# Causal latent attention on one core: rotary pairs exchanged by DMA instead of by a second projection

## The chip, the cores and the metric

The kernel runs on one core of a Trainium2 chip. Times are microseconds (us) of device time for the whole program. A core has TensorE (PE, with its weight loads PEld), VectorE (DVE), ScalarE (ACT), GpSimd (POOL) and SyncE (SP), which here only issues DMAs. Each engine works through its own instructions in order and waits on semaphores that the others raise.

## The reference

The program is a block of three stages: half a feed-forward layer with routed experts, an attention layer, and the same feed-forward layer again. The change touches the attention alone. For 16 sequences of 512 tokens with 256 channels and 16 heads of 16:

```python
q, k, v = heads(layernorm(x) @ c_attn_w.T + c_attn_b)          # (16, 16 heads, 512, 16)
q_lat = q @ q2l_w.T + q2l_b                                    # latents of 32 per head
k_lat = k @ kv2l_w.T + kv2l_b
v_lat = v @ kv2l_w.T + kv2l_b
q_lat = q_lat * cos + rotate_half(q_lat) * sin                 # rotate_half: (x0, x1) -> (-x1, x0)
k_lat = k_lat * cos + rotate_half(k_lat) * sin
q_for_k = q_lat @ wqk_w.T + wqk_b
att = softmax(causal(q_for_k @ k_lat.T * 32 ** -0.5))
y = (att @ v_lat) @ l2o_w.T + l2o_b                            # then joined, @ cproj_w.T + cproj_b
```

## The kernel before

**Quarters and slots.** The attention goes through 64 quarters: a quarter `q` is four heads of one sequence (batch `q // 4`, quarter `c = q % 4` of it). Four heads of 32 latents fill the 128 partitions, and the 512 tokens are the columns. A quarter is cut into 11 slots `s`, one for each bank of scores (`BANKS`). In every slot PE first makes a bank of scores of quarter `q` (`scores`, line 1306), in some slots it multiplies probabilities by values (`weighted`, line 1317), and then it fills the PSUM banks that `ring_slot(q, s)` lists (`fill`). Tables written by hand (`MAX_AT`, `LATENT_AT`, `BATCH_AT`) say which items stand in which slot. The ring has five banks, used one after the other: the item that comes five later waits until ACT or DVE has taken the earlier one.

**Ring items.** `max` fills (11 in a quarter, for a quarter one or two ahead) make scores that DVE reduces to row maxima (line 1553); the first of a quarter, `("max", k, 0)` in slot 4, waits until all 12 DMAs of that quarter's stacks have landed. `latk_s`, `latk` and `latq` are projections of the normed input, each six products of 512 columns (line 1272: a weight and the input are each split into a high and a low float32r part, three products for each half of the channels). `qk` multiplies the rotated query by Wqk in float32 (lines 1275 and 1276). `mt` and `o` are transposes; `xT`, `yT`, `proj` and `v` come twice in each sequence.

**Rotation.** `latk_s` is the key latent with its pairs already swapped, made by a second set of swapped weights. ACT copies it to `rot_ks` (line 1383), POOL multiplies it by the sine (line 1462), DVE multiplies `latk` by the cosine (line 1568), POOL adds the two (line 1467, `k_add`). ACT rounds the sum to the high part (line 1403, `k_hi`) and POOL makes the low part (line 1472, `k_lo`). The query isn't swapped at all: DVE multiplies `latq` by the cosine and by a swapped sine (lines 1564, 1565), and two products, with Wqk and with a swapped Wqk, add up in PSUM. ACT takes the high part of the result (line 1397, `q_hi`), DVE the low part (line 1545, `q_lo`).

**SP's queue.** For every quarter SP issues, in this order: two DMAs `shift` (line 1201), which carry the maxima of the next quarter; after a wait for `k_lo` and `q_lo` of quarter `q + AHEAD` (`AHEAD` is 3), twelve DMAs `stack` (line 1194), which put the split parts of four heads one above the other, SBUF to SBUF; and, for `c == 3`, the output, the residual and the next input of a sequence (`keep_out` line 1210, `load_res` line 1206, `load_x` line 1171). `load_res` waits until the output has landed.

Of the kernel before, what the change touches and what calls it, by code (L numbers as in the profile page):

```python
# [564 lines left out]
def ffn_routed(nc, tag, acc, xtab, cumtab, cend_dram, a):  # L565
# [3 lines left out]
    with ExitStack() as ctx:  # L569
# [76 lines left out]
        with nc.Block() as block:  # L646
# [372 lines left out]
BY_SCALAR = ("latk_s", "v", "yT")  # L1019
LATE = ("qk", "xT")  # L1020
# [13 lines left out]
def attention(nc, tag, src, dst, a):  # L1034
    scale = float(np.float32(L ** -0.5))
    FR = mybir.dt.float32r
    with ExitStack() as ctx:
# [13 lines left out]
        lk_hi = sb("lk_hi", [P, CC, 2, HC, P], FR)  # L1051
        lk_lo = sb("lk_lo", [P, CC, 2, HC, P], FR)
        qk_w = sb("qk_w", [P, 2, P])
        cols = sb("cols", [P, 9])
        lbias = sb("lbias", [P, 3, HC])
        cos = sb("cos", [P, BLK])
        sin = sb("sin", [P, BLK])
        sin_q = sb("sin_q", [P, BLK])
# [10 lines left out]
        xT_lo = sb("xT_lo", [P, CC, BLK], FR)  # L1069
        rot_ks = sb("rot_ks", [P, BLK])  # L1070
# [3 lines left out]
        rot_qs = sb("rot_qs", [P, BLK])  # L1074
        K_HI, K_LO, Q_HI, Q_LO = range(4)
# [26 lines left out]
        latk_w = spare0[:, 2 * P:6 * P].rearrange("p (a b n) -> p a b n", a=2, b=2)  # L1102
# [33 lines left out]
        k_hi_ready = sem("k_hi_ready")  # L1136
        k_rotated = sem("k_rotated")
# [7 lines left out]
        N_CONST = 20  # L1145
# [19 lines left out]
        with nc.Block() as block:  # L1165

            @block.sync
            def _(sp):
# [6 lines left out]
                for dst_, s in ((ident[:], a["ident"]), (wq_rows, a["wq_rows"]), (wk_rows, a["wk_rows"]),  # L1175
                                (latq_w, a["latq"]), (latk_w, a["latk"]), (cols[:], a["cols"]),
                                (cos[:], a["cos"]), (sin[:], a["sin"]), (sin_q[:], a["sin_q"]), (qk_w[:], a["qkw"]),
# [35 lines left out]
                for q in range(FIRST_QUARTER, LAST_QUARTER + 1):  # L1213
# [3 lines left out]
                    if in_quarter(q + AHEAD):  # L1217
                        stack(q + AHEAD)
# [4 lines left out]
                    if c == 3 and 2 <= i + 3 < BATCH:  # L1223
                        load_x(i + 3)
# [3 lines left out]
            def _(pe):  # L1228
                def fill(item):
# [6 lines left out]
                    if kind == "qk":  # L1236
                        wait_taken(pe, ("latq", k, 0))
                    if kind == "latk_s" and k % HC == 0:
# [24 lines left out]
                    elif kind in ("latq", "latk", "latk_s"):  # L1263
                        c = k % HC
                        for h in range(CC):
                            if kind == "latq":
                                w_hi, w_lo = lq_hi[:, h, c, :], lq_lo[:, h, c, :]
                            else:
                                swapped = int(kind == "latk_s")
                                w_hi, w_lo = lk_hi[:, h, swapped, c, :], lk_lo[:, h, swapped, c, :]  # L1270
# [56 lines left out]
                for h in range(CC):  # L1327
                    if h == 1:
                        pe.wait_ge(set_up, 1)
                    for swapped in range(2):  # L1330
                        for c in range(HC):
                            last = pe.matmul(ring[2 * (1 - h) + swapped][:, c * P:(c + 1) * P],
                                             wk_rows[:, c // 2, h * P:(h + 1) * P], latk_w[:, c % 2, swapped, :],
                                             start=True, stop=True)
                    last.then_inc(set_mm, 1)
                for j in range(3):
                    for c in range(HC):
                        pe.matmul(ring[4][:, j * HC + c:j * HC + c + 1],
                                  latq_w[:, c % 2, :] if j == 0 else latk_w[:, c % 2, j - 1, :],
                                  cols[:, c // 2 + (0 if j == 0 else CC):c // 2 + (0 if j == 0 else CC) + 1],  # L1340
                                  start=True, stop=True)
                pe.matmul(ring[4][:, P:2 * P], kv8, l2o8, start=True, stop=True).then_inc(set_mm, 1)
                pe.wait_ge(set_up, 2)
# [8 lines left out]
                pe.wait_ge(set_up, 3)  # L1352
# [3 lines left out]
                pe.wait_ge(set_up, 4)  # L1356
# [3 lines left out]
                pe.wait_ge(set_up, 5)  # L1360
# [11 lines left out]
            def _(act):  # L1372
# [51 lines left out]
                for h in range(CC):  # L1424
                    act.wait_ge(set_mm, 2 + h)
                    for swapped in range(2):
                        last = act.activation(lk_hi[:, h, swapped, :, :].rearrange("p c n -> p (c n)"),
                                              ring[2 * (1 - h) + swapped][:], ACT.Copy)
                    last.then_inc(held_hi, 1)

                for q, s in all_slots():
# [8 lines left out]
                    if s == 10 and q % HC == 1 and 1 <= q // HC + 2 < BATCH:  # L1440
# [3 lines left out]
            def _(pool):  # L1444
# [15 lines left out]
                def k_sin(q):  # L1460
                    wait_taken(pool, ("latk_s", q, 0))
# [33 lines left out]
                pool.wait_ge(set_up, 5)  # L1495

                for q, s in all_slots():
                    if s in SELECT_AT and in_quarter(q - SELECT_AT[s][0]):
                        select(q - SELECT_AT[s][0], SELECT_AT[s][1])
                    if in_quarter(q + AHEAD):  # L1500
                        if s == 1:
                            k_sin(q + AHEAD)
                        elif s == 2:
# [4 lines left out]
                    if c == 3 and s in (3, 6, 7, 9) and 1 <= i + 2 < BATCH:  # L1508
                        ln_apply(i + 2, [(3, 6, 7, 9).index(s)])
# [4 lines left out]
            def _(dve):  # L1514
# [18 lines left out]

                def take(item):
# [7 lines left out]
                    if kind == "qk":  # L1542
# [3 lines left out]
                                                 ALU.add, ALU.subtract).then_inc(dve_taken, 1)  # L1546
                        return
# [14 lines left out]
                    elif kind == "latq":  # L1562
                        bias = lbias[:, 0, k % HC:k % HC + 1]
                        dve.scalar_tensor_tensor(rot_qc[:], w[:], bias, cos[:], ALU.add, ALU.mult)
                        dve.scalar_tensor_tensor(rot_qs[:], w[:], bias, sin_q[:], ALU.add, ALU.mult).then_inc(dve_taken, 1)
                    elif kind == "latk":
                        need(dve, k_rotated, k)
# [161 lines left out]
```

## Time and profile before

| | us |
|---|---|
| median of three runs (3756.32 to 3759.13) | 3758.89 |
| the profiled execution | 3754.21 |
| its span, first to last instruction | 3752.1 |
| attention's quarters in that span, about | 1297 to 2486 |

The profile is of one execution. Its matmul durations overlap, since a matmul starts before the one ahead of it has ended; what a product costs PE is the distance from its start to the next start. "DMA landing" is the time from the start of an issue to the raising of its semaphore.

### The profile page before, as it was taken

The page shows a single profiled execution, that of the slowest core. Times are in us where ns is not written, and L with a number is a line of the kernel's source. Part 1 is how long each engine was busy: PE and PEld are TensorE (multiplying, and loading weights), DVE is VectorE, ACT ScalarE, POOL GpSimd, SP SyncE. Part 2 cuts the span into 40 slices and gives each one's busy share as a digit, 9 for nine tenths or more (in the row PEclk, how much of TensorE's full clock was granted, in tenths as well). Part 3 has the DMA queues.
Part 4 walks back from the last instruction along what each step waited for, and adds up shares of the span by engine and source line. Part 5 has one row for each costly group of instructions (what it writes and reads, how often), then busy time and mean ns, then how long its engine had stood idle before and what let it go on. Part 6 is the DMA issues. An engine that isn't in the chain of part 4 may idle for free. (4 is left out here: it accounts for less than half of the span.)

```text
span 3752.1 us, 59008 instructions
## 1 busy us (share of the span) xinstructions
PE 3510.4 (94%) x21600; PEld 2954.6 (79%) x21600; DVE 1778.0 (47%) x5946; ACT 1215.2 (32%) x2096; POOL 1262.0 (34%) x1331
## 2 busy tenths in 40 slices
PE   7999969999999689999999999969999959999998
PEld 6888859999999556666666666648888859999998
DVE  5555522332232266776777677645555423332232
ACT  3333311111111145555555554533333201111111
POOL 0000014555554334444444444410000035555553
PEclk9999979999999799999999999979999979999999
DMA  3222238788887244444444544432222167788884
GB/s 120 81 79 75 70 109 293 246 269 264 267 266 254 52 108 109 108 112 110 120 103 106 126 109 103 110 110 76 76 76 77 58 239 263 252 269 262 266 267 145
DMA packets 250702, 581.61 MB, mean 155 GB/s; under 512 B 51744, under 2 KB 174816, under 8 KB 233312
## 3 DMA queue, kind: packets, MB, share of 16 engines
q1 hardware_dynamic: 213088, 520.73, 43.2%
q0 software_dynamic: 37376, 57.71, 8.2%
q8 instruction: 149, 2.44, 0.3%
q14 instruction: 89, 0.73, 0.1%
HBM read 404.61 MB, written 71.99 MB: 127 GB/s over the span
## 5 line engine op out<-in xcount | busy, mean ns | idle before, releaser
L762 PE MATMUL r_up<-r_xT,r_w 128*128 128x160 f32 x6144 | 876.4, 301 | 7.8 <-DVE r_hT L920 6.6
L762 PEld LDWEIGHTS r_up<-r_xT,r_w 128*128 128x128 f32 x6144 | 852.6, 192 | 10.2 <-issue 9.1
L1553 DVE CUSTOM_DVE_ANT_0 at_ring<-at_ring,at_mask 128x512 f32<-128x512 f32 (+3 forms) x1024 | 484.5, 510 | 227.6 <-PE at_ring L1255 226.9
L920 DVE TENSOR_TENSOR r_hT<-r_up,r_silu 128x480 f32<-128x480 f32 x256 | 168.0, 657 | 872.3 <-ACT r_silu L827 872.3
L1411 ACT ACTIVATE at_prob<-at_score 128x512 f32<-128x512 f32 (+1 forms) x704 | 382.3, 557 | 235.3 <-PE at_score L1306 230.1
L772 PE MATMUL r_down<-r_hT,r_w 128*128 128x160 f32 x3072 | 440.6, 300 | 6.0 <-DVE r_hT L920 2.0
L772 PEld LDWEIGHTS r_down<-r_hT,r_w 128*128 128x128 f32 x3072 | 423.3, 190 | 12.8 <-issue 12.8
L827 ACT ACTIVATE r_silu<-r_up 128x480 f32<-128x480 f32 x256 | 146.0, 570 | 777.9 <-PE r_up L762 777.9
L686 POOL MEMSET r_unused<- 128x3 f32 x2 | 0.2, 105 | 1043.8 <-POOLq L224 1043.8
L341 PE MATMUL d_down<-d_w,d_hT 128*128 128x256 f32 x1536 | 339.9, 381 | 0.0
L1306 PE MATMUL at_score<-at_stacks 98*128 98x512 f32 (+3 forms) x1024 | 324.7, 369 | 13.6 <-ACT at_prob L1411 13.6
L341 PEld LDWEIGHTS d_down<-d_w,d_hT 128*128 128x128 f32 x1536 | 289.5, 190 | 42.4
L1255 PE MATMUL at_ring<-at_stacks 96*128 96x512 f32 (+3 forms) x1024 | 296.2, 352 | 20.4 <-DMA at_stacks<-at_parts 19.8
L328 PE MATMUL d_up<-d_xT_hi,d_w_hi 128*128 128x512 f32 x768 | 310.4, 404 | 4.3 <-DVE d_hT L507 2.6
L1255 PEld LDWEIGHTS at_ring<-at_stacks 96*128 96x128 f32 x1024 | 174.6, 192 | 177.3 <-DVE at_negmax L1553 79.0
L328 PE MATMUL d_up<-d_xT_hi,d_w_lo 128*128 128x512 f32 x768 | 301.0, 392 | 0.0
L328 PE MATMUL d_up<-d_xT_lo,d_w_hi 128*128 128x512 f32 x768 | 300.7, 392 | 0.0
L507 DVE TENSOR_TENSOR d_hT<-d_up,d_silu 128x512 f32<-128x512 f32 x192 | 132.2, 689 | 294.5 <-ACT d_silu L389 294.0
L1477 POOL TENSOR_SCALAR_AFFINE_SELECT at_prob<-at_prob 128x512 f32<-128x512 f32 x256 | 162.0, 636 | 300.7 <-ACT at_prob L1411 299.5
L684 POOL TENSOR_TENSOR r_unused<-r_unused 128x1 f32<-128x1 f32 x192 | 51.4, 268 | 561.6 <-issue 397.0
L1306 PEld LDWEIGHTS at_score<-at_stacks 98*128 98x128 f32 x1024 | 172.0, 190 | 58.3 <-ACT at_prob L1411 28.5
L389 ACT ACTIVATE d_silu<-d_up 128x512 f32<-128x512 f32 x192 | 114.8, 598 | 288.8 <-PE d_up L328 262.5
(199 smaller groups left out, 5464.9 us busy)
## 6 DMA issues: line engine op xcount, KB each, us to landing
r_w<-in_experts SPq DMA_DIRECT2D x128, 2304.0 KB, 10.0
at_stacks<-at_parts SPq DMA_DIRECT2D x768, 128.0 KB, 2.4
xtab<-d_xln SPq DMA_DIRECT2D x32, 512.0 KB, 3.4
d_xin<-in_x SPq DMA_DIRECT2D x16, 512.0 KB, 5.4
d_xres<-in_x SPq DMA_DIRECT2D x16, 512.0 KB, 4.6
x<-d_xout SPq DMA_DIRECT2D x16, 512.0 KB, 3.0
at_xin<-x SPq DMA_DIRECT2D x16, 512.0 KB, 5.1
at_xres<-x SPq DMA_DIRECT2D x16, 512.0 KB, 4.0
```

The costliest lines, as they stand in the source:

```text
L328: last = pe.matmul(dst[:], w[:, c, o:o + P], x[b.odd][:, c, :], start=(c == 0 and x is xT_hi and w is w1_hi), stop=(c == CC - 1 and w is w ...
L341: last = pe.matmul(down[q][:, (t % 2) * C:(t % 2 + 1) * C], hT[b.odd][:, f, t * P:(t + 1) * P], w2[:, f, :], start=(f == 0), stop=(f == FC ...
L507: dve.tensor_tensor(hT[b.odd][:, f, :], up1[f % 2][:], silu[f % 2][:], ALU.mult)\
L762: last = pe.matmul(dst[:, j * CAP:(j + 1) * CAP], w1[k][:, c, o:o + P], xT[:, c, k, :], start=(c == 0), stop=(c == CC - 1))
L772: last = pe.matmul(down[:, c * CAP:(c + 1) * CAP], w2[k][:, f, c * P:(c + 1) * P], hT[k % 2][:, f, :], start=(f == 0), stop=(f == FC - 1))
L827: act.activation(silu[s][:], up2[s][:, 0:HF * CAP], ACT.Silu).then_inc(silu_ready, 1)
L920: dve.tensor_tensor(hT[k % 2][:, s * HF:(s + 1) * HF, :], up1[s][:, 0:HF * CAP].rearrange("p (f n) -> p f n", f=HF), silu[s][:].rearrange( ...
L1255: last = pe.matmul(w[:, j * width:(j + 1) * width], stacks[k % HC][0:STACK, 1, h, t * P:(t + 1) * P], stacks[k % HC][0:STACK, 0, h, 0:widt ...
L1306: last = pe.matmul(score[n % 2][:, j * W[kt]:(j + 1) * W[kt]], st_[:, 0, h, kt * P:(kt + 1) * P], st_[:, 1, h, kt * P:BLK], start=True, st ...
L1411: act.activation(prob[kt][:, heads[0]:heads[0] + len(heads), :].rearrange("p h n -> p (h n)"), score[n % 2][:, 0:len(heads) * W[kt]], ACT. ...
L1477: pool.affine_select(prob[kt][:, :, 0:P], prob[kt][:, :, 0:P], [[0, 4], [1, P]], ALU.is_ge, 0.0, base=0, channel_multiplier=-1).then_inc(s ...
L1553: last = dve.tensor_tensor_reduce(w[:, j * width:(j + 1) * width], w[:, j * width:(j + 1) * width], mask[:, BLK - width:BLK], -1.0, 3.0e38 ...
```

## The change

The second key projection and its weights go, and so does the second product with Wqk. Both latents are now made unswapped; ACT writes them with their bias to `lat_k` and `lat_q` (SBUF), and SP copies each to `rot_ks` and `rot_qs` with neighbouring partitions exchanged, in two DMAs of 64 rows each. POOL multiplies both copies by the sine (`q_sin` is new), DVE adds the query's halves (`q_add` is new), and `qk` is one product. The latents are made a quarter earlier (`AHEAD + 1`), `latk` and `latq` move to slots 6 and 7, `qk` from slot 6 to slot 4, the items of a sequence to slots 0 and 1. Of the twelve stack DMAs six now stand ahead of the swaps and six behind them. The ring keeps its five banks and the scores their two.

```diff
-LATENT_AT = {0: "latk_s", 1: "latk", 3: "latq", 6: "qk"}
-BATCH_AT = {(0, 8): ("xT", 0, 1), (0, 9): ("xT", 1, 1), (1, 2): ("yT", 0, -1), (1, 3): ("yT", 1, -1),
-            (2, 8): ("proj", 0, -1), (2, 9): ("proj", 1, -1), (3, 8): ("v", 0, 1), (3, 9): ("v", 1, 1)}
+LATENT_AT = {6: ("latk", AHEAD + 1), 7: ("latq", AHEAD + 1), 4: ("qk", AHEAD)}
+BATCH_AT = {(0, 0): ("xT", 0, 1), (0, 1): ("xT", 1, 1), (1, 0): ("yT", 0, -1), (1, 1): ("yT", 1, -1),
+            (2, 0): ("proj", 0, -1), (2, 1): ("proj", 1, -1), (3, 0): ("v", 0, 1), (3, 1): ("v", 1, 1)}
...
-                def stack(q):
-                    sp.wait_ge(k_lo_ready, q + 1)
-                    wait_taken(sp, ("qk", q, 0))
-                    need(sp, score_ready, NB * (q - HC + 1))
-                    for h in range(4):
+                def swap_pairs(q):
+                    for ready, swapped, x, y in ((lat_k_ready, k_swapped, lat_k, rot_ks),
+                                                 (lat_q_ready, q_swapped, lat_q, rot_qs)):
+                        sp.wait_ge(ready, q + 1)
+                        need(sp, k_rotated if x is lat_k else q_rotated, q)
+                        for odd in range(2):
+                            sp.dma_start(y[odd:P:2, :], x[1 - odd:P:2, :]).then_inc(swapped, 16)
+
+                def stack(q, heads):
+                    if 0 in heads:
+                        sp.wait_ge(k_lo_ready, q + 1)
+                        wait_taken(sp, ("qk", q, 0))
+                        need(sp, score_ready, NB * (q - HC + 1))
+                    for h in heads:
...
                     if in_quarter(q + AHEAD):
-                        stack(q + AHEAD)
+                        stack(q + AHEAD, (0, 1))
+                    if in_quarter(q + AHEAD + 1):
+                        swap_pairs(q + AHEAD + 1)
+                    if in_quarter(q + AHEAD):
+                        stack(q + AHEAD, (2, 3))
                     if c == 3 and in_batch(i - 1):
                         keep_out(i - 1)
                     if c == 3 and in_batch(i):
                         load_res(i)
-                    if c == 3 and 2 <= i + 3 < BATCH:
+                    if c == 2 and 2 <= i + 3 < BATCH:
                         load_x(i + 3)
...
                     elif kind == "qk":
-                        pe.matmul(w[:], qk_w[:, 0, :], rot_qc[:], start=True, stop=False)
-                        last = pe.matmul(w[:], qk_w[:, 1, :], rot_qs[:], start=False, stop=True)
+                        last = pe.matmul(w[:], qk_w[:], rot_q[:], start=True, stop=True)
...
-                    if kind == "latk_s":
-                        need(act, k_rotated, k)
+                    if kind == "latk":
+                        need(act, k_swapped, 32 * k)
                         wait_filled(act, item)
-                        act.activation(rot_ks[:], w[:], ACT.Identity, bias=lbias[:, 2, k % HC:k % HC + 1])\
-                           .then_inc(act_taken, 1)
+                        act.activation(lat_k[:], w[:], ACT.Identity, bias=lbias[:, 1, k % HC:k % HC + 1])\
+                           .then_inc(lat_k_ready, 1)
+                    elif kind == "latq":
+                        need(act, q_swapped, 32 * k)
+                        wait_filled(act, item)
+                        act.activation(lat_q[:], w[:], ACT.Identity, bias=lbias[:, 0, k % HC:k % HC + 1])\
+                           .then_inc(lat_q_ready, 1)
...
+                def q_sin(q):
+                    pool.wait_ge(q_swapped, 32 * (q + 1))
+                    pool.tensor_tensor(rot_qs[:], rot_qs[:], sin[:], ALU.mult).then_inc(q_sin_ready, 1)
...
                         if s == 1:
+                            q_sin(q + AHEAD)
+                        elif s == 2:
                             k_sin(q + AHEAD)
-                        elif s == 2:
+                        elif s == 3:
                             k_add(q + AHEAD)
...
+                def q_add(q):
+                    dve.wait_ge(q_sin_ready, q + 1)
+                    if q >= 1:
+                        wait_filled(dve, ("qk", q - 1, 0))
+                    wait_taken(dve, ("latq", q, 0))
+                    dve.tensor_tensor(rot_q[:], rot_qc[:], rot_qs[:], ALU.add).then_inc(q_rotated, 1)
...
                     for item in vector_slot(q, s):
                         take(item)
+                    if s == 2 and in_quarter(q + AHEAD):
+                        q_add(q + AHEAD)
```

On PE, in the middle of the attention, slots 3 to 7 of a quarter stood as follows before (`lq_hi` is a query weight, `at_negmax` the transpose `mt`, the first 128x512 line of L1255 the `max` fill that waits for the stacks):

```order
L1306 MATMUL at_score<-at_stacks 128x384
L1255 MATMUL at_ring<-at_stacks 128x512
L1306 MATMUL at_score<-at_stacks 128x384
L1255 MATMUL at_ring<-at_stacks 128x128 x4
L1286 MATMUL at_ring<-at_ident,at_o 128x128 x4
L1306 MATMUL at_score<-at_stacks 128x384
L1317 MATMUL at_obank<-at_prob,at_v 32x512 x4
L1255 MATMUL at_ring<-at_stacks 128x512
L1275 MATMUL at_ring<-at_rot_qc,at_qk_w 128x512
L1276 MATMUL at_ring<-at_rot_qs,at_qk_w 128x512
```

The same place on PE after the change:

```order
L1323 MATMUL at_score<-at_stacks 128x384
L1276 MATMUL at_ring<-at_stacks 128x512
L1293 MATMUL at_ring<-at_rot_q,at_qk_w 128x512
L1323 MATMUL at_score<-at_stacks 128x384
L1276 MATMUL at_ring<-at_stacks 128x128 x4
L1303 MATMUL at_ring<-at_ident,at_o 128x128 x4
L1323 MATMUL at_score<-at_stacks 128x384
L1334 MATMUL at_obank<-at_prob,at_v 32x512 x4
L1276 MATMUL at_ring<-at_stacks 128x512
L1290 MATMUL at_ring<-at_xT_hi,at_lk_hi 128x512
```

The product with Wqk now follows directly on the fill that waits for the stacks, and the key latent (the first of its six products is the last row) stands where Wqk stood.

SP's queue over two quarters before:

```order
L1201 DMA at_stacks<-at_m_both 1x16x128 x2
L1194 DMA at_stacks<-at_parts 32x2x512 x12
L1201 DMA at_stacks<-at_m_both 1x16x128 x2
L1194 DMA at_stacks<-at_parts 32x2x512 x12
L1206 DMA at_xres<-x 128x4x256
```

SP's queue over two quarters after:

```order
L1218 DMA at_stacks<-at_m_both 1x16x128 x2
L1211 DMA at_stacks<-at_parts 32x2x512 x6
L1201 DMA at_rot_ks<-at_lat_k 64x512 x2
L1201 DMA at_rot_qs<-at_lat_q 64x512 x2
L1211 DMA at_stacks<-at_parts 32x2x512 x6
L1218 DMA at_stacks<-at_m_both 1x16x128 x2
L1211 DMA at_stacks<-at_parts 32x2x512 x6
L1201 DMA at_rot_ks<-at_lat_k 64x512 x2
L1201 DMA at_rot_qs<-at_lat_q 64x512 x2
L1211 DMA at_stacks<-at_parts 32x2x512 x6
```

Four swaps of the following quarter's latents now stand inside each quarter's twelve stacks.

## Rows read from the trace of the kernel before

**Rows 1.** Busy time by stretch: a sequence (four quarters), and a stream of stacks.

```profile
core 0: us, PE busy (x) PEld busy (x) DVE busy (x) ACT busy (x) POOL busy (x), PEclk, DMA share, GB/s
1880.40:1951.90 71.50, 69.52 (x422) 47.23 (x421) 51.00 (x180) 37.68 (x70) 32.71 (x34) 1.00 0.47 112
...
1953.80:1963.50 9.70, 9.11 (x57) 5.78 (x56) 6.98 (x28) 6.95 (x11) 3.67 (x4) 1.00 0.71 162
```

**Rows 2.** Line 1397 (`q_hi`, once a quarter): duration ns, first and last start.

```profile
L1397 ACT ACTIVATE at_parts<-at_ring,at_cols x64: 687/688/690, 1310.2 to 2434.7; 128x512 fp32r<-128x512 f32 x64
```

**Rows 3.** PE's waits for stacks in the attention: total us, times, longest.

```profile
PE at_ring L1255 <- DMA at_stacks<-at_parts: 8.8, 9, 2.7
```

**Rows 4.** Around the last stacks, in order of time: PE [idle before], SP, PE.

```profile
2429.93 0.41 PE L1255 MATMUL at_ring<-at_stacks 96*128 96x512 f32 x1
...
2436.67 7.72 SPq L1194 DMA_DIRECT2D at_stacks<-at_parts  x12
...
2446.32 0.50 PE L1255 MATMUL at_ring<-at_stacks 96*128 96x512 f32 x1 [2.72 <-DMA at_stacks<-at_parts]
```

**Rows 5.** PE in order of time, one quarter: start us, duration, instruction.

```profile
1903.52 0.40 PE L1272 MATMUL at_ring<-at_xT_hi,at_lk_hi 128*128 128x512 f32 x1
...
1904.92 0.39 PE L1306 MATMUL at_score<-at_stacks 98*128 98x512 f32 x1
...
1910.57 0.40 PE L1255 MATMUL at_ring<-at_stacks 96*128 96x512 f32 x1
1910.81 0.34 PE L1306 MATMUL at_score<-at_stacks 98*128 98x384 f32 x1
1910.98 0.56 PE L1255 MATMUL at_ring<-at_stacks 96*128 96x128 f32 x4
...
1913.44 1.02 PE L1275 MATMUL at_ring<-at_rot_qc,at_qk_w 128*128 128x512 f32 x2
1914.30 1.02 PE L1276 MATMUL at_ring<-at_rot_qs,at_qk_w 128*128 128x512 f32 x2
```

**Rows 6.** DVE in order of time, same quarter: narrow maxima, then `q_lo`.

```profile
1913.02 0.29 DVE L1553 CUSTOM_DVE_ANT_0 at_ring<-at_ring,at_mask 128x128 f32<-128x128 f32 x1
...
1913.98 0.25 DVE L1575 RECIPROCAL at_orec<-at_ring 128x16 f32<-128x16 f32 x1
...
1916.50 0.75 DVE L1545 SCALAR_TENSOR_TENSOR at_parts<-at_ring,at_cols,at_parts 128x512 fp32r<-128x512 f32 x1
```

**Rows 7.** SP's issues in order of time, from the same quarter on.

```profile
1912.42 1.20 SPq L1201 DMA_DIRECT2D at_stacks<-at_m_both  x2
1917.33 8.74 SPq L1194 DMA_DIRECT2D at_stacks<-at_parts  x12
1926.11 0.59 SPq L1210 DMA_DIRECT2D x<-at_xres  x1
1929.48 0.37 SPq L1206 DMA_DIRECT2D at_xres<-x  x1
```

**Rows 8.** Issue ns min/median/max of stacks, their landing, and of a constant.

```profile
L1194 SPq DMA_DIRECT2D at_stacks<-at_parts x768: 585/598/2202, 1311.8 to 2443.8; - x192
...
DMA to landing us min/median/max: 2.3/2.4/4.2
...
L1181 SPq DMA_DIRECT2D at_cos<-in_cos x1: 432/432/432, 1265.1 to 1265.1; - x1
```

**Rows 9.** Groups by line: count, busy us, mean ns, idle before and releaser.

```profile
L1462 POOL TENSOR_TENSOR at_rot_ks<-at_rot_ks,at_sin 128x512 f32<-128x512 f32 x64 | 82.4, 1288 | 250.0 <-ACT at_rot_ks L1383 250.0
L1565 DVE SCALAR_TENSOR_TENSOR at_rot_qs<-at_ring,at_lbias,at_sin_q 128x512 f32<-128x512 f32 x64 | 47.5, 742 | 0.0
L1383 ACT ACTIVATE at_rot_ks<-at_ring,at_lbias 128x512 f32<-128x512 f32 x64 | 43.9, 686 | 70.7 <-PE at_ring L1272 70.7
L1403 ACT ACTIVATE at_parts<-at_rot_k 128x512 fp32r<-128x512 f32 x64 | 40.0, 625 | 9.1 <-POOL at_rot_k L1467 9.1
L1539 DVE TENSOR_TENSOR at_xT_lo<-at_ring,at_xT_hi 128x512 fp32r<-128x512 f32 x32 | 21.9, 685 | 2.0 <-ACT at_xT_hi L1387 2.0
```

More of the change, by code:

```diff
@@ L1005, in ring_slot @@
     out = [("max", q + ahead, n) for ahead, n in MAX_AT.get(s, []) if in_quarter(q + ahead)]
-    if s in LATENT_AT and in_quarter(q + AHEAD):
-        out.append((LATENT_AT[s], q + AHEAD, 0))
+    if s in LATENT_AT and in_quarter(q + LATENT_AT[s][1]):
+        out.append((LATENT_AT[s][0], q + LATENT_AT[s][1], 0))
     if s == 5 and in_quarter(q - 1):
@@ L1016, in ring_slot @@
     return out
-BY_SCALAR = ("latk_s", "v", "yT")
-LATE = ("qk", "xT")
+BY_SCALAR = ("v", "yT")
+LATE = ("qk", "xT", "latk", "latq")
 def vector_slot(q, s):
@@ L1236, in fill @@
                     if kind == "qk":
-                        wait_taken(pe, ("latq", k, 0))
-                    if kind == "latk_s" and k % HC == 0:
+                        pe.wait_ge(q_rotated, k + 1)
+                    if kind == "latk" and k % HC == 0:
                         wait_taken(pe, ("xT", k // HC, 1))
@@ L1262, in fill @@
                             last = pe.transpose(w[:, t * P:(t + 1) * P], xln[:, t, n * P:(n + 1) * P], ident[:])
-                    elif kind in ("latq", "latk", "latk_s"):
+                    elif kind in ("latq", "latk"):
                         c = k % HC
+                        hi, lo = (lq_hi, lq_lo) if kind == "latq" else (lk_hi, lk_lo)
                         for h in range(CC):
[L1266 to L1270, printed above, removed]
+                            w_hi, w_lo = hi[:, h, c, :], lo[:, h, c, :]
                             for j, (lw, x) in enumerate(((w_hi, xT_hi), (w_hi, xT_lo), (w_lo, xT_hi))):
@@ L1327, in _ @@
                 for h in range(CC):
[L1328 to L1336, printed above, removed]
[L1337 to L1340 removed]
+                    for c in range(HC):
+                        last = pe.matmul(ring[2 + h][:, c * P:(c + 1) * P], wk_rows[:, c // 2, h * P:(h + 1) * P],
+                                         latk_w[:, c % 2, :], start=True, stop=True)
+                last.then_inc(set_mm, 1)
+                for j, lat in enumerate((latq_w, latk_w)):
+                    for c in range(HC):
+                        col = c // 2 + j * CC
+                        pe.matmul(ring[4][:, j * HC + c:j * HC + c + 1], lat[:, c % 2, :], cols[:, col:col + 1],
                                   start=True, stop=True)
                 pe.matmul(ring[4][:, P:2 * P], kv8, l2o8, start=True, stop=True).then_inc(set_mm, 1)
[L1343 removed]
+                pe.wait_ge(set_up, 1)
                 for h in range(CC):
@@ L1423, in _ @@
                 act.activation(lq_hi[:, 1, :, :].rearrange("p c n -> p (c n)"), ring[1][:], ACT.Copy).then_inc(held_hi, 1)
[L1424 to L1429, printed above, removed]
+                act.wait_ge(set_mm, 2)
+                act.activation(lk_hi[:, 0, :, :].rearrange("p c n -> p (c n)"), ring[2][:], ACT.Copy)
+                act.activation(lk_hi[:, 1, :, :].rearrange("p c n -> p (c n)"), ring[3][:], ACT.Copy).then_inc(held_hi, 1)
                 for q, s in all_slots():
@@ L1546, in take @@
                                                  ALU.add, ALU.subtract).then_inc(dve_taken, 1)
+                        return
+                    if kind == "latk":
+                        need(dve, k_rotated, k)
+                        dve.wait_ge(lat_k_ready, k + 1)
+                        dve.scalar_tensor_tensor(rot_kc[:], w[:], lbias[:, 1, k % HC:k % HC + 1], cos[:],
+                                                 ALU.add, ALU.mult).then_inc(dve_taken, 1)
+                        return
+                    if kind == "latq":
+                        need(dve, q_rotated, k)
+                        dve.wait_ge(lat_q_ready, k + 1)
+                        dve.scalar_tensor_tensor(rot_qc[:], w[:], lbias[:, 0, k % HC:k % HC + 1], cos[:],
+                                                 ALU.add, ALU.mult).then_inc(dve_taken, 1)
                         return
@@ L1561, in take @@
                         dve.tensor_tensor(m_lo, w[0:4 * TPB, 0:P], m_hi.bitcast(F32), ALU.subtract).then_inc(dve_taken, 1)
[L1562 to L1567, printed above, removed]
-                        dve.scalar_tensor_tensor(rot_kc[:], w[:], lbias[:, 1, k % HC:k % HC + 1], cos[:],
-                                                 ALU.add, ALU.mult).then_inc(dve_taken, 1)
                     elif kind == "o":
@@ L1687, in laid_out @@
                 rows = slice(64 * half + HD * h, 64 * half + HD * (h + 1))
[L1688 to L1690 removed]
+                lat[rows, half, L * h:L * (h + 1)] = w.T
+        m[name] = lat
     qkw = np.zeros((P, P), np.float32)
```

75 lines of the change are left out of this document (38 added, 37 removed).

## The prediction

> **What bounds the kernel now.** I read the attention by stretches, then the distance from quarter to quarter, then what PE waits for. Over one sequence PE is busy 69.52 of 71.50 us, 97%, at a granted clock of 1.00; DVE follows with 51.00, ACT and POOL are at about half [rows 1]. `q_hi`, which stands once in a quarter, starts 64 times between 1310.2 and 2434.7: (2434.7 - 1310.2) / 63 = 17.85 us a quarter [rows 2]. So PE sets the pace. What stands behind it shows where PE had less to do: PE waits for stacks only nine times, 8.8 us in all, but the longest, 2.72 us, is in the first quarter without latents [rows 3, 4]. There the fill that needs the stacks (call its start M) came at 2429.93 and the next at 2446.32: 16.39 us without PE being the cause. That is a loop through SP: M, `qk`, `q_hi`, `q_lo`, then twelve issues, the landing of the last, the next M. From M to SP's first issue it took 2436.67 - 2429.93 = 6.74 us, the other 9.65 are issues and landing [rows 4]. The loop lies only 1.5 us under PE's 17.85, so it decides how much of what PE saves can be kept.
>
> **What the change takes from PE.** Durations of matmuls overlap, so I take distances of starts. The six products of `latk_s` run from 1903.52 to 1904.92, 1.40 us; one float32 product with Wqk is 1914.30 - 1913.44 = 0.86 us [rows 5]. Together 2.26 us a quarter: PE alone would need 17.85 - 2.26 = 15.6 us. Sixty quarters have all of the work (the first four and last three lack parts of it), so 135 us is the most that this can bring in them.
>
> **The loop through SP after the change.** I add it up from M, the start of the fill that waits for the stacks.
> - M to SP's first stack. `qk` follows directly: the fill itself takes 1910.81 - 1910.57 = 0.24, `qk` 0.86, the score ahead of the narrow maxima 1910.98 - 1910.81 = 0.17, the four narrow fills 0.56 [rows 5]: they are full at M + 1.83. DVE needs 1913.98 - 1913.02 = 0.96 for them [rows 6], done at M + 2.85 with 0.06 for the signal. `q_hi` meanwhile starts at M + 1.3 (the fill 0.24 and `qk`'s 1.02 until full, rows 5's duration) and takes 0.69 [rows 2, 5], done at M + 2.0, so it is covered by 0.85. `q_lo` takes 0.75 and SP starts 1917.33 - 1916.50 - 0.75 = 0.08 after it [rows 6, 7]: M + 3.7. That is 3.0 us earlier than the 6.74 of before.
> - The issues. Twelve took 7.72 us where none of them was held up, 0.64 each [rows 4]. Now there are sixteen from the first stack to the last, because four swaps stand between. The trace has no swap of alternate partitions. Its price lies between the 0.43 us of a constant's issue and the 0.60 (0.64 with the gap) of a stack's, which also goes SBUF to SBUF in 64 runs of 2 KB [rows 8]; I take 0.64. The sixteenth starts 15 x 0.64 + 0.1 = 9.7 us after the first.
> - Landing 2.4 us [rows 8] and 0.1 until PE starts. Sum: 3.7 + 9.7 + 2.5 = 15.9 us.
> - Held-up issues. The longest took 2.2 us against a median of 0.6 [rows 8], and the twelve of 1917.33 took 8.74 instead of 7.72 [rows 7]. I count 0.5 us a quarter, half of that difference.
> - Once in a sequence (`c == 3`) `keep_out`, the wait for its landing and `load_res` keep SP from 1926.11 to 1929.85, 3.7 us, and the two shifts 1.2 [rows 7]. Before, SP then stood idle from 1913.62 to 1917.33, 3.7 us a quarter, which covered it [rows 7]. Now SP is through the stacks at M + 3.7 + 10.3 + 0.5 = 14.5, with these at 19.4, and the next first stack is due at 16.4 + 3.7 = 20.1: still covered, by 0.7. But the 512 KB of the residual then move beside the stacks, in which the DMA engines are already busy 0.71 [rows 1]. I allow 1 us a sequence, 0.2 a quarter.
>
> So a quarter takes 15.9 + 0.5 + 0.2 = 16.6 us, and PE waits 1.0 us in it at the stacks.
>
> **The rest of the edits.** POOL gets `q_sin`, 1.29 us, taken as `k_sin` [rows 9]; ACT copies both latents with a bias instead of one, 0.69 more [rows 9]. With 32.71 and 37.68 us busy in a sequence [rows 1] both have room. DVE loses 0.74 and gains `q_add`, at most 0.69 by the nearest row [rows 9]: nothing. The price that counts is the key's chain: the last of the four swaps starts 9 issues, 5.9 us, after the first stack, lands 2.4 later, then come `q_sin`, `k_sin`, `k_add` (3.9), `k_hi` (0.63) and `k_lo` (another 1.29), 14.3 us with signals [rows 8, 9], or M + 18.0, against the 16.6 + 3.7 = 20.3 at which `q_lo` lets SP start. It is covered by 2.3 us; if a swap landed later than 4.7 us, this chain would set the pace. A select of POOL's, which PE needs behind the narrow fills and the transposes that follow the next M, stands behind `k_add`, which ends at M + 16.1, 0.5 ahead of that M: covered too. What PE loses by `mt` no longer standing behind six products of `latq` (it has to wait for the maxima of slot 2) falls into the wait of 1.0 us for the stacks.
> Setup makes two swapped weights less, each an ACT copy and a DVE subtraction that wait for one another, 4 x 0.69 = 2.8 us; the way to the first stacks is longer by a swap's landing 2.4 and a POOL step 1.29, 3.7 us; the last quarter's loop has no swaps, 4 x 0.64 = 2.6 less [rows 8, 9]. Net -1.7.
>
> **Sum.** 60 x (17.85 - 16.6) = 75, and 1.7: 76.7 us. The profiled execution took 3754.2, 4.7 under the median of the runs shown; 3754.2 - 76.7 = 3677.5, which I state as 3678; from the median it would be 3682. The other times below are made in the same way, with the 1.7.
>
> **Rivals.**
> - *PE stays the bound.* If the swaps issue in 0.43 and nothing holds SP up, the loop is 15.9 - 0.8 = 15.1 us, under PE's 15.6. Then 60 x 2.25 = 135 are saved: about 3618. For it: a plain issue does take 0.43 [rows 8]; against: every stack, SBUF to SBUF, took 0.585 or more. The Trainium skill (DMA: Bandwidth & Descriptors, section Issuing engines are not separate DMA queues) says that the sequencer's time to initiate a DMA is usually small relative to the DMA itself. By that rule the issues would not count and the sum would be this rival's; here sixteen issues of 0.64 stand against one landing of 2.4.
> - *SP gets fuller than I count.* Loads beside the stacks, held-up issues in every quarter, or the 3.7 us of `c == 3` uncovered: 0.5 to 1.0 us a quarter more, T = 17.1 to 17.6, 45 to 15 us saved, 3708 to 3738. For it: an execution of twelve issues did cost 1.0 more [rows 7].
> - *Slower: swaps of alternate partitions are dear to issue.* All four stand in the loop. From 0.64 + (17.85 - 16.6) / 4 = 0.95 us each on, the quarter is longer than before; at 1.5 us it is 16.6 + 3.4 = 20.0, 60 x 2.15 = 129 lost, 3881. For it: issues of 1 to 2.2 us exist [rows 8]; against: the median of 768 is 0.598, so they are rare for 64 runs of 2 KB.
> - *No change.* The swaps cost about those 0.95 us each, and PE's 2.26 us turn into waiting at the stacks: within 7.5 us of 3754.
>
> **How the numbers follow.** My own case 0.50 (swap between 0.43 and 0.70, held-up issues 0 to 0.8: T from 16.1 to 17.0, 3648 to 3702); PE the bound 0.18; SP fuller 0.18; slower 0.10; no change 0.04. The measurement tells 0.2%, 7.5 us, from no change. Faster is 0.50 + 0.18 + 0.18 = 0.86, same 0.04, slower 0.10. The range, 3612 to 3736, takes in my case, most of PE's and the fuller SP; it leaves out the slower case, no change and some of PE's, 0.2 together.
>
> **What would show it.** In the trace of after: starts of `q_hi` 16.6 us apart instead of 17.85; PE waiting about 1.0 us a quarter at the max fill, released by the stacks' DMA, as the longest of its waits; SP's sixteen issues in about 10.3 us, swaps at 0.6 each; SP starting 3.7 us after that fill; `k_lo` done before `q_lo`. PE busy about 94% of a sequence. I am wrong if PE waits there for nothing (then the loop is shorter than I think), if POOL waits for the swaps until `k_lo` comes after `q_lo`, or if swaps take more than 0.7 us to issue.

## The result, and the profile after

The changed kernel took 3797.01 us (median of 4 runs, 3793.04 to 3803.49), the kernel before 3757.61 in the same place (3755.63 to 3759.13): ratio 1.0108, 95% interval 1.0096 to 1.012. It is slower by 39 us, where 77 us less, 3678, was forecast, and it lies outside the range. The profiled execution has a span of 3795.7 against 3752.1.

The views are read over the 64 quarters from the first `q_hi` to the last. This is that row of the line `q_hi`, and under it the swaps, issue times in ns and landing in us:

```profile
L1414 ACT ACTIVATE at_parts<-at_ring,at_cols x64: 682/687/692, 1312.0 to 2481.2; 128x512 fp32r<-128x512 f32 x64
...
L1201 SPq DMA_DIRECT2D at_rot_ks<-at_lat_k x128: 523/596/687, 1302.2 to 2471.4; - x128
L1201 SPq DMA_DIRECT2D at_rot_qs<-at_lat_q x128: 464/589/702, 1304.0 to 2472.7; - x128
...
DMA to landing us min/median/max: 1.9/2.1/4.2
```

(2481.2 - 1312.0) / 63 = 18.56 us a quarter, against 17.85 [rows 2]: 44.7 us more between first and last, which is all of the 43.6 by which the span grew. The swaps are cheap, as forecast (0.59 to issue, 2.1 to land).

Busy time by stretch shows where the 44.7 us are. The kernel before, all quarters; the second line is the sum over the stretches in which the granted clock was at the lower of its two levels (1.2 GHz instead of 2.4):

```profile
core 0: us, PE busy (x) PEld busy (x) DVE busy (x) ACT busy (x) POOL busy (x), PEclk, DMA share, GB/s
1310.20:2434.70 1124.50, 1077.10 (x6423) 730.29 (x6423) 790.87 (x2790) 574.33 (x1050) 500.09 (x519) 0.99 0.46 110
...
sum 17.00, PE 12.22 PEld 7.62 DVE 5.30 ACT 1.59 POOL 4.35; mean PE 6.11 PEld 3.81 DVE 2.65 ACT 0.79 POOL 2.18
```

The changed kernel, all quarters, then one of its half-speed stretches, then the sum over all 32 of them:

```profile
1312.00:2481.20 1169.20, 1019.71 (x5899) 680.43 (x5899) 805.09 (x2768) 617.27 (x1111) 598.77 (x583) 0.92 0.52 134
1978.10:1985.00 6.90, 5.97 (x20) 3.38 (x21) 2.96 (x9) 4.80 (x10) 2.88 (x3) 0.51 0.07 15
...
sum 189.80, PE 170.13 PEld 107.29 DVE 96.14 ACT 91.84 POOL 77.36; mean PE 5.32 PEld 3.35 DVE 3.00 ACT 2.87 POOL 2.42
```

Three sums come out of these rows. If busy time at half the clock is counted half, PE's *work* is 1019.71 - 85.1 = 934.6 us at full speed, against 1077.10 - 6.1 = 1071.0 before: 136.4 less, the 135 of the forecast. The *clock* costs 85.1 - 6.1 = 79.0 us more. PE's *idle time* is 1169.20 - 1019.71 = 149.5 instead of 1124.50 - 1077.10 = 47.4: 102.1 more. -136.4 + 79.0 + 102.1 = +44.7. (Kernels with the same work come out between 934 and 950 us by this count, so a difference in work under some 15 us tells nothing.)

PE's waits in these stretches say what it was idle for (us in total, times, longest), first before, then after:

```profile
PE at_ring L1255 <- DMA at_stacks<-at_parts: 17.1, 10, 7.1
PE at_ring L1272 <- DVE at_xT_lo L1539: 14.6, 15, 1.0
PE at_score L1306 <- ACT at_prob L1411: 12.6, 30, 0.6
...
PE at_ring L1259 <- DVE at_negmax L1553: 0.3, 1, 0.3
```

```profile
PE at_score L1323 <- ACT at_prob L1428: 61.9, 74, 3.4
PE at_ring L1280 <- DVE at_negmax L1592: 59.5, 62, 2.0
PE at_ring L1276 <- DMA at_stacks<-at_parts: 25.4, 13, 9.5
```

Two waits that hardly existed carry it: scores that wait for ACT's exponentials, +49.3, and `mt`, the transpose of the maxima, +59.2. The stacks, where 60 us were forecast, have +8.3, and the wait at line 1272 for `xT_lo`, 14.6 before, is gone. The two large ones show in PE's order of time. `mt`:

```profile
1960.16 0.62 PE L1276 MATMUL at_ring<-at_stacks 96*128 96x384 f32 x2
1960.62 0.40 PE L1323 MATMUL at_score<-at_stacks 98*128 98x512 f32 x1
1962.40 0.28 PE L1280 MATMUL at_ring<-at_ident,at_negmax 128*16 128x128 f32 x1 [1.38 <-DVE at_negmax L1592]
```

The two fills at the top are the last that the maxima need; DVE reduces them while PE has one score to make and then nothing. Before, the six products of `latq` stood in that place. The wait is 0.82 or 0.83 us in 28 of its 62 places; it is 1.38 here because DVE also makes the two halves of `xT_lo` between the maxima (0.69 us at 1959.72, 0.68 at 1961.13), once in a sequence, since the change moved `xT` to slots 0 and 1. The other wait, once a sequence, on ACT and on PE:

```profile
1972.82 1.28 ACT L1387 ACT_TABLE_LOAD   x1
1976.38 0.20 ACT L1387 ACTIVATE at_std<-at_varp 128x4 f32<-128x4 f32 x1 [2.28 <-DVE at_varp L1547]
1976.60 1.28 ACT L1428 ACT_TABLE_LOAD   x1
1977.90 0.60 ACT L1428 ACTIVATE at_prob<-at_score 128x512 f32<-128x512 f32 x1
```

```profile
1975.19 0.60 PE L1306 MATMUL at_ring<-at_ident,at_ytok 128*128 128x128 f32 x4
1978.55 0.79 PE L1323 MATMUL at_score<-at_stacks 98*128 98x512 f32 x1 [2.76 <-ACT at_prob L1428]
...
1982.70 1.91 PE L1293 MATMUL at_ring<-at_rot_q,at_qk_w 128*128 128x512 f32 x2
```

ACT's square root for a later sequence's norm (`std_of`) needs another table, 1.28 us to load and 1.28 to load back, and between the two it waits 2.28 us for DVE's variance: from 1972.82 to 1977.90 ACT makes no exponential, both score banks are full, PE stands for 2.76 us. Then the clock is halved for 6.9 us (the 1978.10 row above; Wqk's two passes take 1.91 us instead of the 1.02 of [rows 5]). The 14 waits of this kind are 39 us of the 49. The change had moved `std_of` from slot 10 of `c == 1` to slot 10 of `c == 0`, an edit that the description of the change doesn't show and that the prediction didn't price:

```diff
-                    if s == 10 and q % HC == 1 and 1 <= q // HC + 2 < BATCH:
+                    if s == 10 and q % HC == 0 and 1 <= q // HC + 2 < BATCH:
                         std_of(q // HC + 2)
```

The stall itself is old. In the kernel before, PE passed the same stall of ACT with `latk_s` and `latk`:

```profile
1598.92 0.39 PE L1272 MATMUL at_ring<-at_xT_hi,at_lk_hi 128*128 128x512 f32 x1
...
1600.09 0.40 PE L1272 MATMUL at_ring<-at_xT_hi,at_lk_lo 128*128 128x512 f32 x1
1601.06 0.50 PE L1306 MATMUL at_score<-at_stacks 98*128 98x512 f32 x1 [0.58 <-ACT at_prob L1411]
```

### The profile page after: what moved, and what is told of

Same layout as the page of the kernel before. It is cut to its first block and busy times, and to the rows that moved or that the text cites. A ratio compares the mean times of both kernels' runs of the same rounds, so it can differ in the third digit from the quotient of the medians.

```text
span 3795.7 us, 58629 instructions
## 1 busy us (share of the span) xinstructions
PE 3448.4 (91%) x21064; PEld 2901.0 (76%) x21064; DVE 1796.2 (47%) x5943; ACT 1259.3 (33%) x2158; POOL 1362.6 (36%) x1395
## 5 line engine op out<-in xcount | busy, mean ns | idle before, releaser
L1323 PE MATMUL at_score<-at_stacks 98*128 98x512 f32 (+3 forms) x1024 | 356.8, 400 | 63.0 <-ACT at_prob L1428 63.0
L1276 PEld LDWEIGHTS at_ring<-at_stacks 96*128 96x128 f32 x1024 | 192.6, 212 | 197.7 <-DVE at_negmax L1592 84.7
L1276 PE MATMUL at_ring<-at_stacks 96*128 96x512 f32 (+3 forms) x1024 | 315.5, 374 | 26.1 <-DMA at_stacks<-at_parts 25.8
L1495 POOL TENSOR_SCALAR_AFFINE_SELECT at_prob<-at_prob 128x512 f32<-128x512 f32 x256 | 181.5, 712 | 439.0 <-ACT at_prob L1428 438.8
L1323 PEld LDWEIGHTS at_score<-at_stacks 98*128 98x128 f32 x1024 | 188.5, 200 | 116.1 <-ACT at_prob L1428 97.1
```

What stands on the lines that cost most here:

```text
L1276: last = pe.matmul(w[:, j * width:(j + 1) * width], stacks[k % HC][0:STACK, 1, h, t * P:(t + 1) * P], stacks[k % HC][0:STACK, 0, h, 0:widt ...
L1323: last = pe.matmul(score[n % 2][:, j * W[kt]:(j + 1) * W[kt]], st_[:, 0, h, kt * P:(kt + 1) * P], st_[:, 1, h, kt * P:BLK], start=True, st ...
L1495: pool.affine_select(prob[kt][:, :, 0:P], prob[kt][:, :, 0:P], [[0, 4], [1, P]], ALU.is_ge, 0.0, base=0, channel_multiplier=-1).then_inc(s ...
```

## The experiments

Theory A: PE loses at `mt` and at `std_of`, which both lost the products that covered them, and the clock falls behind these waits. Rival B: the loop through SP sets the quarter whatever else is mended. Rival C: the waits count by their idle time, and the clock is not at fault. All ran three rounds. In the table the medians are of all runs; idle time, half-speed time and the time of a quarter are of the one profiled execution, worked out as above, us.

| | median | ratio, 95% interval | a quarter | PE idle | at half speed |
|---|---|---|---|---|---|
| before (beside each) | 3753 to 3758 | 1 | 17.85 | 47.4 | 17.0 |
| the change | 3797.01 | 1.0108 (1.0096 to 1.012) | 18.56 | 149.5 | 189.8 |
| e1 `latq` in slot 3 | 3743.14 | 0.9973 (0.9962 to 0.9983) | 17.60 | 125.1 | 109.0 |
| e2 `std_of` later | 3740.61 | 0.9967 (0.9954 to 0.9979) | 17.50 | 119.4 | 92.5 |
| e3 both | 3693.34 | 0.9837 (0.982 to 0.9853) | 16.90 | 102.4 | 43.8 |
| e4 products added | 3775.50 | 1.0062 (1.0045 to 1.0079) | 18.16 | 118.1 | 110.0 |
| e5 `qk` in slot 3 | 3701.56 | 0.9867 (0.9851 to 0.9884) | 16.98 | 109.3 | 25.2 |
| e6 two more issues | 3775.10 | 1.0059 (1.0042 to 1.0076) | 18.17 | 154.5 | 107.0 |
| b1 `std_of` in before | 3756.44 | 1.0013 (1.0003 to 1.0023) | 17.91 | 50.0 | 23.8 |
| e7 `qk` ahead of the fill | 3645.06 | 0.971 (0.9694 to 0.9727) | 16.10 | 66.7 | 24.4 |

**e1: the changed kernel with `latq` back in slot 3, ahead of `mt`.** (PE's wait for a sequence's `xT` moves with it, from `latk` to `latq`, which now comes first; so it does in e3, e5, e6 and e7.)

```
-LATENT_AT = {6: ("latk", AHEAD + 1), 7: ("latq", AHEAD + 1), 4: ("qk", AHEAD)}
+LATENT_AT = {6: ("latk", AHEAD + 1), 3: ("latq", AHEAD + 1), 4: ("qk", AHEAD)}
```

> The six products of latq go back to slot 3, in front of the transpose mt. Theory A (PE's wait of 1.38 us for the last maxima, 58 us in all, is bare because latq no longer stands there; idle time also brings half-speed clock): the wait of mt falls under 10 us in all, half-speed time falls by a third or more, the kernel takes 3797 - 58 - 25 = about 3715 us. Rival B (the loop through SP is what sets the quarter): the idle time only moves to the fill that waits for the stacks, 3780 to 3797 us.

3743.14, 54 us under the changed kernel. PE's waits:

```profile
PE at_score L1323 <- ACT at_prob L1428: 60.2, 74, 4.4
PE at_ring L1276 <- DMA at_stacks<-at_parts: 28.8, 16, 10.2
PE at_ring L1303 <- DVE at_rot_qc L1584: 15.5, 58, 0.3
PE at_ring L1290 <- DVE at_xT_lo L1566: 13.5, 15, 1.5
```

The wait of `mt` is gone and didn't reappear at the stacks, so B falls. It gave less than A's number because two smaller waits, of `o` for a bank and of `latq` for the input, took 29 us of the 59 back. In all, idle time fell by 24 us and the clock's cost by 41 (85.1 to 43.9).

**e2: the changed kernel with `std_of` in slot 5 of `c == 1`**, half a quarter later, when the variance is done: ACT's waits for it, 31.6 us in 14 places in the changed kernel, are gone.

```
-                    if s == 10 and q % HC == 0 and 1 <= q // HC + 2 < BATCH:
+                    if s == 5 and q % HC == 1 and 1 <= q // HC + 2 < BATCH:
```

> ACT's square root of the layernorm goes from the end of slot 10 of the first quarter (where ACT waits for DVE's statistics) to slot 5 of the next, ahead of latk and latq on PE. Theory A: PE's wait of 2.7 us for the exponentials once in a sequence (41 us in 15) goes, and with it the 6.8 us at half speed behind each (15 x 3.4 = 51 us): 3797 - 92 = about 3705 us. Rival C (the clock does not matter): 3797 - 41 = 3756 us. Rival B (the loop through SP bounds): 3780 to 3797 us.

3740.61, 56 us under the changed kernel. PE's waits:

```profile
PE at_ring L1280 <- DVE at_negmax L1592: 62.2, 62, 2.0
PE at_ring L1276 <- DMA at_stacks<-at_parts: 25.4, 17, 9.6
PE at_score L1323 <- ACT at_prob L1428: 22.9, 60, 0.7
```

Of the wait for exponentials 39 us are gone, `mt`'s is as it was. 56 us is more than the idle time alone can be (C: 3756); the profiled execution, at 3729.48 the fastest of the six and 11 us under their median, has 30 us less of idle time and 97 us less at half speed, which cost 43. It is between A and C.

**e3: both edits.**

> Both moves. Theory A with the loop through SP as a floor (16.6 us a quarter): 3797 - 58 - 41 - 77 = 3621 us if nothing else bounds, not under 3678 if the loop holds as it was predicted, with PE then waiting about 1 us a quarter for stacks. Rival B: 3780 to 3797 us.

3693.34: 104 us under the changed kernel, about what the two gave one by one (54 + 56), and now faster than before by 1.6%. It is nearer to 3678 than to 3621, so something is left that the two edits don't touch. One round of the loop through SP shows a part of it. PE (the fill M that waits for the stacks, then the next M):

```profile
1901.92 0.50 PE L1276 MATMUL at_ring<-at_stacks 96*128 96x512 f32 x1
...
1918.52 0.50 PE L1276 MATMUL at_ring<-at_stacks 96*128 96x512 f32 x1 [1.44 <-DMA at_stacks<-at_parts]
```

and SP between them:

```profile
1905.67 4.45 SPq L1211 DMA_DIRECT2D at_stacks<-at_parts  x6
1910.22 1.19 SPq L1201 DMA_DIRECT2D at_rot_ks<-at_lat_k  x2
1911.51 1.18 SPq L1201 DMA_DIRECT2D at_rot_qs<-at_lat_q  x2
1912.73 3.90 SPq L1211 DMA_DIRECT2D at_stacks<-at_parts  x6
```

From M to the first stack 1905.67 - 1901.92 = 3.75 (forecast 3.7); sixteen issues until 1916.63, 10.96 (10.3, and 0.5 for held-up ones); the next M 1.89 later; together 1918.52 - 1901.92 = 16.60, the forecast's own number. Not every round is like it: of the 56 that end from 1431.71 to 2375.07, 20 end in a wait for stacks, and those took 16.0 to 17.8 us, 16.76 in the median. So the loop is one bound of e3 and PE's own path the other. PE's longest sum of waits here is that for the stacks:

```profile
PE at_ring L1276 <- DMA at_stacks<-at_parts: 43.7, 26, 10.2
PE at_score L1323 <- ACT at_prob L1428: 19.9, 60, 0.3
```

**e4: the changed kernel with twelve products more in each sequence**, whose result is overwritten, ahead of the second `yT` transpose, just where PE is about to stand for the exponentials.

```
                     elif kind == "yT":
+                        if n == 1:
+                            for j in range(12):
+                                pe.matmul(w[:], lk_hi[:, 0, k % HC, :], xT_hi[:, 0, :], start=True, stop=True)
```

> Twelve products that nothing reads (1 x 512 columns each, 2.8 us at full speed) ahead of the second yT transpose, once in a sequence, just where PE waits 2.7 us for the exponentials; nothing else is changed. Theory A (the wait lets the granted clock fall, which costs 3.4 us a time): the half-speed stretch behind it goes, about 3797 - 40 = 3757 us although PE does 45 us more work. Rival C (the clock does not matter, PE's wait is the whole price): 3797 us, or up to 10 us more.

3775.50, 21 us *less* than without them. All quarters:

```profile
1310.10:2454.10 1144.00, 1025.90 (x6067) 692.12 (x6067) 800.12 (x2768) 616.16 (x1111) 604.00 (x583) 0.95 0.53 137
```

Full-speed work is 1025.90 - 47.6 = 978.3, 43.7 more than in the changed kernel; idle time is 31.4 less, and the clock costs 37.5 less: -25.2. If idle time were all (C), 43.7 us of work put into 31.4 us of waiting would have cost 12 us. With more work the granted clock rose from 0.92 to 0.95, so here the clock followed PE's idle time, not its load. A holds here in sign and place; it had expected 18 us more of it.

**b1: the kernel before with `std_of` in slot 5 of `c == 2`**, a control for e2.

```
-                    if s == 10 and q % HC == 1 and 1 <= q // HC + 2 < BATCH:
+                    if s == 5 and q % HC == 2 and 1 <= q // HC + 2 < BATCH:
```

> The kernel before, with ScalarE's std_of moved from slot 10 of c==1 to slot 5 of c==2, and nothing else: a control for e2_std_later. Theory A (in the kernel before the swap product and latk, 2.8 us of TensorE's work, stood behind std_of and hid it; the change took them away): nothing to be had here, 3744 to 3758 (at most the 0.58 us that TensorE waits there in 15 places, 9 us). Rival: moving std_of helps any kernel of this family by what it brought e2_std_later, 56 us: about 3700.

3756.44, ratio 1.0013: nothing gained. PE's waits for exponentials fall from 12.6 to 4.4 us, those for the stacks rise from 17.1 to 27.8:

```profile
PE at_ring L1255 <- DMA at_stacks<-at_parts: 27.8, 19, 7.1
...
PE at_score L1306 <- ACT at_prob L1411: 4.4, 16, 0.3
```

So ACT's stall cost the kernel before next to nothing; it was the change, which took its cover, that made it dear.

**e6: e3 with a third swap DMA for each latent**, into a tile that is not read. It asks whether SP's issues bound e3.

```
+                        sp.dma_start((extra_k if x is lat_k else extra_q)[0:P:2, :], x[1:P:2, :]).then_inc(swapped, 16)
```

> The kernel of e3_both with a third swap transfer for each latent, into tiles that nobody reads, so SP issues 18 transfers a quarter instead of 16; the vector work waits for all three. Theory L (SP's issues are in the loop that sets the quarter in e3_both): two issues of 0.60 to 0.64 us are 1.2 to 1.28 us a quarter, 72 to 77 us in 60 quarters, less the slack that three of the four quarters of a sequence have: 3740 to 3770, with TensorE waiting for stacks for 60 us or more. Theory N (SP has room): 3690 to 3705.

3775.10, 82 us over e3, a little more than L's 77, and the waits for the stacks go from 43.7 us in 26 places to 100.9 in 52:

```profile
PE at_ring L1279 <- DMA at_stacks<-at_parts: 100.9, 52, 12.0
```

So SP's issues do stand in the loop. A quarter is 18.17 - 16.90 = 1.27 us longer, two issues of 0.60 to 0.64, but that it fits so well is chance: of the 80 us between the first and the last `q_hi`, 52 are idle time and 30 are the clock's, whose half-speed time goes from 43.8 to 107.0 us. By the rule of the Trainium skill that the prediction weighed (DMA: Bandwidth & Descriptors, section Issuing engines are not separate DMA queues: the sequencer's time to initiate a DMA is usually small beside the DMA) two issues more would have changed little; the measurement decides against it for sixteen small DMAs in one queue, 0.60 us each beside 2.1 to landing.

**e5: e3 with `qk` moved to slot 3, behind `latq`**, so that `q_lo` no longer stands behind the fill that waits for the stacks.

```
-LATENT_AT = {6: ("latk", AHEAD + 1), 3: ("latq", AHEAD + 1), 4: ("qk", AHEAD)}
+LATENT_AT = {6: ("latk", AHEAD + 1), 3: ("latq", AHEAD + 1)}
...
+    if s == 3 and in_quarter(q + AHEAD):
+        out.append(("qk", q + AHEAD, 0))
...
-    return now[:1] + late + now[1:]
+    return late + now if s == 4 else now[:1] + late + now[1:]
```

> The kernel of e3_both (latq in slot 3, std_of in slot 5 of c==1), with qk moved from slot 4 to slot 3, right behind latq, and VectorE taking the low half of q ahead of the maxima in slot 4. In e3_both the part of q that the stacks need stands behind the ring fill that waits for the stacks of the quarter before, so SP's sixteen issues and PE's score wait for each other in a loop of 16.6 by the prediction's sum; TensorE waits there 27.6 us for stacks in 28 places. Theory L (that loop is what is left): with the product out of the loop, q's low half is done some 2 to 3 us earlier against the maximum, the loop falls to about 13.5 to 14.5 a quarter, below TensorE's own work, and TensorE's waits for stacks fall under 8 us: 3693 less 20 to 38, so 3655 to 3673. Theory N (the waits for stacks in e3_both have another cause, or TensorE's work and clock are all that is left): 3685 to 3700, stacks still waited for by over 20 us.

3701.56: close to N's numbers, but not for N's reason. PE's waits:

```profile
PE at_ring L1305 <- DVE at_rot_qc L1586: 33.5, 59, 0.7
PE at_ring L1295 <- DVE at_rot_q L1561: 33.4, 32, 9.8
```

The stacks aren't waited for any more, so L had the loop right. What it gave went to other waits: `o`'s for a bank rose from 14.6 to 33.5, and `qk` is now so early that the rotated query (`rot_q`), which has its own swap to wait for, isn't ready. A part of that is the sum `q_add` itself: it takes 1.17 us in the median here and 0.69 in the changed kernel. It was long where one of POOL's products or sums was running as it started, as the one of 1.75 us at 1968.16, beside a product of POOL from 1968.08 to 1969.36.

**e7: e3 with `qk` in slot 4, but first in it, and ahead of that slot's maxima on DVE too.**

```
+    if s == 4 and in_quarter(q + AHEAD):
+        out.insert(0, ("qk", q + AHEAD, 0))
...
-LATE = ("qk", "xT", "latk", "latq")
+LATE = ("xT", "latk", "latq")
...
-    return now[:1] + late + now[1:]
+    return late + now if s == 4 else now[:1] + late + now[1:]
```

> The kernel of e3_both with qk left in slot 4 but put ahead of that slot's ring fill, and taken by VectorE ahead of that slot's maxima. Against e5_qk_early the query latent gets the products of about one slot, 0.9 to 1.5 us, more for its swap, sine and sum before qk wants it, and the low half of q still stands ahead of the fill that waits for the stacks. Theory L2 (e3_both waits for the stacks because q's low half stood behind that fill; e5_qk_early only gave the gain back at qk's wait for the summed latent, 21.2 us in 32 places, and at o's wait for a bank): both waits fall under 8 us, 3692 less 15 to 30, so 3660 to 3680. Rival N2 (the query latent's own round, once a quarter, and not the place of qk, holds the quarter near 16.9 to 17.0): the wait stays at qk or moves on to the next item, 3688 to 3702.

3645.06, 2.9% faster than before and 15 us better than L2 expected. First the `q_hi` row, then the stretch of all quarters, then PE's waits:

```profile
L1416 ACT ACTIVATE at_parts<-at_ring,at_cols x64: 666/687/690, 1313.5 to 2327.8; 128x512 fp32r<-128x512 f32 x64
```

```profile
1313.50:2327.80 1014.30, 947.64 (x5892) 639.04 (x5892) 805.24 (x2765) 614.06 (x1111) 599.28 (x582) 0.99 0.59 154
```

```profile
PE at_ring L1295 <- DVE at_rot_q L1561: 20.8, 21, 8.7
PE at_score L1325 <- ACT at_prob L1430: 19.7, 63, 0.3
```

16.10 us a quarter, PE busy 93%, the clock at 0.99, and stacks waited for 1.1 us in all: PE is the bound again, and 1.75 of the change's 2.26 us a quarter arrive.

## Why the prediction was wrong

- **What PE saves: right.** 2.26 us a quarter and 135 in all were forecast; 136.4 us of full-speed work are gone, to within the 15 us of that count.
- **The swaps: right.** 0.64 was taken, 0.59 was measured; they landed in 2.1, not 2.4. The rival that ended slower rested on their price, and isn't what happened.
- **The loop through SP: right, but it didn't bind.** One round of e3 took its 16.60 us, the rounds there that end in a wait for stacks 16.76 in the median, and e6 shows that SP's issues stand in it. In the changed kernel a quarter took 18.56, and SP was not what PE waited for (25.4 us in 13 places, instead of 60 us in 60). The prediction took a missing wait there as a sign of a shorter loop; here it was the sign of a longer path of PE's own.
- **"What PE loses by `mt` ... falls into the wait of 1.0 us for the stacks": the step that failed.** It put PE's own path at 15.6 us a quarter and `mt` inside the slack up to 16.6. The path measured is 18.56, 0.4 of it at stacks: to the 15.6 come 0.94 at `mt`, 0.78 at the exponentials and 1.25 by the clock (59.2, 49.3 and 79.0 us over 63 quarters). `mt` alone would have looked safe: 15.6 of work and 0.95 of waiting (59.5 us in 62 quarters) are 16.55, just under the loop's 16.6. But that takes the granted clock as 1.00 in whatever idle time comes. In e2, where `mt` is the one big wait left, the clock stands at half for 92.5 us and costs 41.6, 0.66 a quarter, and a quarter takes 17.50. Time that PE waits ahead of M is only free if PE afterwards runs as fast as before.
- **The move of `std_of` was not priced: the other miss.** The prediction looked at ACT's and POOL's busy share and found room. The room is no help when a stall of 5 us (1972.82 to 1977.90) meets a PE with two score banks of lead and no other product in its order: 39 us of idle time in 14 places, and part of the clock.
- **The clock: the third.** 79.0 us, more than either wait. The prediction read 1.00 in one sequence [rows 1] and carried it over; that reading belonged to a PE that was busy 97%. The forecast had 60 us of idle time where 102 came, and nothing for the clock: 42 + 79 is, to within 2, the 120 us between the forecast's -75 and the +45 measured.
- **The key's chain: right; DVE: not quite nothing.** DVE's busy time between the first and the last `q_hi` rose by 14 us (790.87 to 805.09). SP waited for `q_lo` and not for the key (126.0 us in 58 places at `q_lo`'s line). In e5, where `q_lo` is earlier, SP does wait for the key's low part, 42.8 us in 56 places: the chain was the next in line, as the cover of 2.3 us said.
- **Setup and end: right.** The way to the first `q_hi` is 1.8 us longer and that from the last to the end 2.9 shorter, -1.1 instead of -1.7.

How the clock's cost divides between the two waits is shown only in part. By place, in the trace of the changed kernel: the 14 half-speed stretches that begin at `std_of`'s wait cost 43 us, the 15 others from 1360.3 on 33, the first three 9 (before, 6). By experiment: without `mt`'s wait 41 us went (e1), without `std_of`'s 43 (e2), with both mended 69 (e3), so the two are not quite independent. It wasn't tried why `o`'s wait for a bank, 14.6 us in e3, is gone in e7.

## What to carry to other kernels

When products are taken out of the engine that is the bound, look at what each of them stood in front of. Here `mt`'s wait was 0.3 us in all in the trace before and 59.5 without its cover, the one behind `std_of` 0.58 us and then 2.76. List the stalls of the other engines (a table load, a transpose's round trip) that fall into the same slots. Then sum the idle time that appears and treat the clock as part of its price. Moving the product that a dependent needs ahead of the one that waits, as in e7, was worth another 48 us (3693.34 to 3645.06).

## What the runs showed of the hardware

TensorE's granted clock fell to its lower level behind short waits, 29 times between 1360.3 and 2481.2 in the changed kernel (165 of 1121 us). Fourteen of these stretches begin at a wait for the exponentials of 2.5 to 3.4 us, 13 behind a wait of `mt` of 1.38 us or more, alone or with one for stacks nearby, and two behind waits for stacks of 2.81 and 1.46. The shortest is the 1.38 us that ended at 2336.37:

```profile
2336.50:2340.00 3.50, 3.50 (x9) 2.04 (x9) 1.73 (x5) 1.57 (x3) 2.23 (x2) 0.51 0.54 143
```

The same wait that ended at 1962.40 was not followed by a fall (1.00 from 1962.40 to 1964.00), and none of the many of 0.83 alone was. The kernel before, whose waits between 1360.5 and 2434.7 were at most 1.1 us, kept the upper level throughout. The Trainium skill (TensorE: Matmul & The Clock Gate, section A second HAM failure mode: psum-queue depth-cycling) tells of a kernel whose TensorE idles briefly but often between groups of matmuls and whose clock for that goes to and fro between its two levels. This trace agrees, and e4 adds that products nobody needs, put into such a wait, made the whole 21 us faster.
